# The gram products of a recommendation tower in strips of 32 instead of 64 columns

**Profile.** One profiled execution on the slowest core, in us unless ns is written; L12 is line 12 of the kernel. 1 busy time (PEld: TensorE's weight loads), 2 busy tenths in 40 slices (PEclk: granted clock), 3 DMA queues, 4 the chain that ended last, 5 costly groups with the idle time before them and its releaser, 6 DMA issues.

```text
span 106.1 us, 2520 instructions
## 1 busy us (share of the span) xinstructions
PE 99.6 (94%) x1017; PEld 84.5 (80%) x1017; DVE 70.6 (67%) x146; ACT 55.0 (52%) x100; POOL 65.2 (61%) x72
## 2 busy tenths in 40 slices
PE   5999997799999999999999999989999899998982
PEld 5965875487666777889998999979999799957970
DVE  4999999999999999946945193422465423375211
ACT  4465169970994795696918082450265324353020
POOL 2777777777777777777777777777777760000000
PEclk9999999999999999999999999999999999999999
DMA  2999999999974121112122122222122111000000
GB/s 44 338 375 390 372 292 341 235 318 335 362 213 182 49 53 49 49 48 59 51 49 56 49 56 49 57 65 57 49 49 56 49 49 25 6 0 0 6 0 1
DMA packets 6073, 12.96 MB, mean 122 GB/s; under 512 B 1951, under 2 KB 2719, under 8 KB 6062
## 3 DMA queue, kind: packets, MB, share of 16 engines
q1 hardware_dynamic: 3838, 8.27, 22.7%
q0 software_dynamic: 2080, 4.26, 15.3%
q10 hardware_dynamic: 144, 0.26, 1.2%
HBM read 12.79 MB, written 0.00 MB: 121 GB/s over the span
## 4 chain that ended last, share of the span: by engine, by line
PE 71%; DVE 17%; issue 3%; ACT 3%; DMA 3%; DVEq 0%
PE bank_a L342 15%; PE bank_m L383 11%; DVE hot_dve L510 9%; PE bank_a L303 9%; PE bank_a L305 7%; PE bank_m L394 7%; PE bank_t L322 5%; DVE table_lo L530 4%; PE bank_a L351 4%; PE bank_m L303 4%; DVE upper L519 4%; PE bank_m L375 3%; PE bank_m L305 3%; DMA id_rows<-in_onehot_ids 3%; PE bank_t L402 2%
## 5 line engine op out<-in xcount | busy, mean ns | idle before, releaser
L261 POOL DMA_INDIRECT x<-in_table,ids_sb x65 | 64.5, 992 | 21.0 <-issue 18.3
L510 DVE TENSOR_SCALAR hot_dve<-id_rows,row_id 128x1024 fp32r<-128x1024 int16 (+2 forms) x44 | 26.0, 641 | 0.3 <-DMA id_rows<-in_onehot_ids 0.3
L303 PE MATMUL bank_a<-hot_dve,table_hi 128*128 128x512 f32 x52 | 21.8, 419 | 1.2 <-DVE hot_dve L510 0.9
L305 PE MATMUL bank_a<-hot_dve,table_lo 128*128 128x512 f32 x52 | 20.4, 393 | 0.0
L500 DVE COPY gram<-bank_a 32x216 f32<-32x216 f32 (+1 forms) x24 | 10.8, 448 | 7.6 <-PE bank_a L342 7.2
L342 PE MATMUL bank_a<-xt 128*64 128x54 f32 x512 | 15.8, 223 | 0.0
L342 PEld LDWEIGHTS bank_a<-xt 128*64 128x64 f32 x512 | 15.3, 138 | 0.5 <-issue 0.2
L303 PEld LDWEIGHTS bank_a<-hot_dve,table_hi 128*128 128x128 f32 x52 | 9.8, 188 | 6.8 <-DVE hot_dve L510 4.6
L650 ACT COPY gram<-bank_a 32x216 f32<-32x216 f32 (+1 forms) x24 | 9.4, 390 | 9.1 <-PE bank_a L342 8.3
L671 ACT CAST table_hi<-upper 128x1024 fp32r<-128x1024 f32 (+2 forms) x10 | 10.2, 1030 | 5.6 <-DVE upper L519 5.5
L530 DVE TENSOR_TENSOR table_lo<-raw,upper 128x512 fp32r<-128x512 f32 (+1 forms) x18 | 12.4, 703 | 0.3
(11 more groups left out here) (50 smaller groups left out, 110.4 us busy)
## 6 DMA issues: line engine op xcount, KB each, us to landing
raw<-in_table SPq DMA_DIRECT2D x8, 512.0 KB, 7.0
x<-in_table,ids_sb POOLq DMA_INDIRECT x65, 2.7
id_rows<-in_onehot_ids SPq DMA_DIRECT2D x3, 256.0 KB, 8.3
w1p_sb<-in_w_pairs SPq DMA_DIRECT2D x1, 756.0 KB
raw<-in_table SPq DMA_DIRECT2D x1, 640.0 KB, 4.9
whole<-in_table SPq DMA_DIRECT2D x2, 256.0 KB, 4.3
w_sb<-in_w SPq DMA_DIRECT2D x1, 512.0 KB
id_rows<-in_onehot_ids ACTq DMA_DIRECT2D x1, 256.0 KB, 3.3
```

The source lines that it names most:

```text
L261: pool.indirect_dma_start(x[t % 2][:, s - min(K_OF[t % 2::2]), :], None, tables[f][:, :], bass.IndirectOffsetOnAxis(ap=ids_sb[:, t, f:f + ...
L303: pe.matmul(to, table_hi[(k - 1) % TABLE_RING][:, cols], hot[:, i * width:(i + 1) * width], start=(c == 0), stop=False)
L305: mm = pe.matmul(to, table_lo[(k - 1) % TABLE_RING][:, cols], hot[:, i * width:(i + 1) * width], start=False, stop=(c == CHUNKS[u] - 1))
L510: dve.tensor_scalar(hot_dve[n % RING_DVE][:, 0:width], id_rows[u][:, :], row_id[CHUNKS[u]][:, c:c + 1], None, ALU.is_equal).then_inc(hot_d ...
```

**Timings so far.**

| | before |
|---|---|
| device time, median of 3 | 108.03 us |
| profiled execution, its own time | 107.82 us |
| its span in the profile | 106.1 us |
| TensorE matmul busy | 99.6 us (94%) |
| TensorE weight load busy | 84.5 us (80%) |
| VectorE busy | 70.6 us (67%) |
| ScalarE busy | 55.0 us (52%) |
| GpSimd busy | 65.2 us (61%) |
| chain that ended last: TensorE / VectorE / ScalarE | 71% / 17% / 3% of the span |
| gram matmuls (L342) on that chain | 15% of the span |
| granted TensorE clock | 1.0 |

**Reference program.**

```python
e = jnp.stack([tbl_0[ids[:, 0]], ..., tbl_25[ids[:, 25]]], axis=1)      # 512 x 26 x 128
combined = jnp.concatenate([e, r_dense_x[:, None, :]], axis=1)          # 512 x 27 x 128
interact = jnp.einsum('bfd,bgd->bfg', combined, combined)
z = interact[:, _TRIU_I, _TRIU_J].reshape(512, -1)                      # 512 x 351
h = jnp.concatenate([z, r_dense_x], axis=1)
h = jnp.maximum(h @ W_top1 + b_top1, 0.0)                               # 479 -> 512
h = jnp.maximum(h @ W_top2 + b_top2, 0.0)                               # 512 -> 256
y = h @ W_top3                                                          # 256 -> 1
```

**Change tried.** In tiles 0 to 2 each sample has a matmul of its own: 32 weight columns against 27 moving ones, with the result in one of four strips of 32 partitions. A bank then holds only what counts, and one copy of 128 x 216 evicts it; VectorE takes banks 0 and 2, ScalarE 1 and 3. The number of matmuls for a tile is doubled, from 64 to 128. The gram of such a tile is made in two halves of two banks each, with other products between them; for tile 2 these include the transposes of the first two groups of tile 3. Tile 3 keeps pairs of samples, three pieces and strips (`move_last_gram` is the `move_gram` of before).

```diff
--- before.py
+++ after.py
@@ -48,8 +48,12 @@
 PAIR = 2
 FP = 32
 QUADS = 4
-
-GRAM_PIECES = [(0, 2), (2, 3), (3, 4)]
+LAST = TILES - 1
+
+GRAM_PIECES = [[(q, q + 1) for q in range(QUADS)] if t < LAST else [(0, 2), (2, 3), (3, 4)] for t in range(TILES)]
+PIECES_READY = [sum(len(p) for p in GRAM_PIECES[:t]) for t in range(TILES)]
+
+PIECES_MOVED = [2, 4, 6, 9]
 RQ = R // QUADS
 J = 3
 NI = SLOTS // J
@@ -323,30 +327,33 @@
                                           x[t % 2][:, s - min(K_OF[t % 2::2]), :], ident[:, :])
                     mm.then_inc(group_ready, 1)
 
-            def grams(t):
-
-                by_dve, by_act = groups_moved(group_count[t + 1])
-                pe.wait_ge(xt_dve, by_dve)
-                pe.wait_ge(xt_act, by_act)
-                pe.wait_ge(embedded, moved_for(t))
-                pe.wait_ge(dense_placed, 1)
-                pe.wait_ge(pads_ready, 1)
-                for q in range(QUADS):
+            def grams(t, quads):
+
+
+                if quads[0] == 0:
+                    by_dve, by_act = groups_moved(group_count[t + 1])
+                    pe.wait_ge(xt_dve, by_dve)
+                    pe.wait_ge(xt_act, by_act)
+                    pe.wait_ge(embedded, moved_for(t))
+                    pe.wait_ge(dense_placed, 1)
+                    pe.wait_ge(pads_ready, 1)
+                n = 1 if t < LAST else PAIR
+                for q in quads:
                     if q == 2 and t > 0:
 
                         pe.wait_ge(zt_dve, t)
                         pe.wait_ge(zt_act, t)
                     for r in range(RQ):
-                        for a in range(S // PAIR):
-                            p = S * (q * RQ + r) + PAIR * a
-                            mm = pe.matmul(bank_a[PAIR * FP * a:PAIR * FP * (a + 1), q, PAIR * SLOTS * r:PAIR * SLOTS * (r + 1)],
-                                           xt[:, t, p:p + PAIR, :], xt[:, t, p:p + PAIR, 0:SLOTS], start=True, stop=True)
-                    if q + 1 in [b for _, b in GRAM_PIECES]:
+                        for a in range(S // n):
+                            p = S * (q * RQ + r) + n * a
+                            mm = pe.matmul(bank_a[n * FP * a:n * FP * (a + 1), q, n * SLOTS * r:n * SLOTS * (r + 1)],
+                                           xt[:, t, p:p + n, :], xt[:, t, p:p + n, 0:SLOTS], start=True, stop=True)
+                    if q + 1 in [b for _, b in GRAM_PIECES[t]]:
                         mm.then_inc(gram_ready, 1)
 
             def fold(t):
-                pe.wait_ge(gram_dve, len(GRAM_PIECES) * (t + 1))
-                pe.wait_ge(gram_act, len(GRAM_PIECES) * (t + 1))
+                pe.wait_ge(gram_dve, PIECES_MOVED[t])
+                pe.wait_ge(gram_act, PIECES_MOVED[t])
                 for i in range(NI):
                     mm = pe.transpose(bank_a[0:J * R, i // GROUP, (i % GROUP) * P:(i % GROUP + 1) * P],
                                       gram[:, J * i:J * i + J, :], ident[:, :])
@@ -424,17 +431,23 @@
             look_up(4, range(CHUNKS[4]))
             turn_groups(1, range(0, 2))
 
-            grams(0)
-            look_up(5, range(CHUNKS[5]))
+            grams(0, (0, 1))
+            look_up(5, range(0, 5))
+            grams(0, (2, 3))
+            look_up(5, range(5, CHUNKS[5]))
             fold(0)
             turn_groups(1, range(2, 3))
             turn_pairs(0)
             turn_groups(1, range(3, GROUPS[1]))
-            for n in range(C1):
+
+            grams(1, (0, 1))
+            for n in range(C1 // 2):
                 layer_1_dense(0, n)
-
-            grams(1)
-            layer_1(0, False)
+                layer_1_pairs(0, n)
+            grams(1, (2, 3))
+            for n in range(C1 // 2, C1):
+                layer_1_dense(0, n)
+                layer_1_pairs(0, n)
             fold(1)
             layer_2(0, 0)
             layer_2(0, 1)
@@ -444,20 +457,22 @@
             turn_groups(2, range(3, GROUPS[2]))
             layer_2(1, 0)
 
-            grams(2)
+            grams(2, (0, 1))
             layer_2(1, 1)
-            fold(2)
+            turn_groups(3, range(0, 2))
+            grams(2, (2, 3))
             for n in range(C1):
                 layer_1_dense(2, n)
+            fold(2)
+            turn_groups(3, range(2, 3))
             turn_pairs(2)
-            turn_groups(3, range(0, 3))
             layer_1(2, False)
             turn_groups(3, range(3, 4))
             layer_2(2, 0)
             turn_groups(3, range(4, GROUPS[3]))
             layer_2(2, 1)
 
-            grams(3)
+            grams(3, range(QUADS))
             layer_3(0, TILES - 1)
             fold(3)
             for n in range(C1):
@@ -477,10 +492,16 @@
                     eng_copy(xt[:, t, :, slots[0]:slots[0] + len(slots)],
                              bank_t[:, n % 2, 0:len(slots) * P].rearrange("d (s p) -> d p s", p=P)).then_inc(done, 1)
 
-        def move_gram(eng, eng_copy, done, t, strips):
-
-            for n, (b, e) in enumerate(GRAM_PIECES):
-                eng.wait_ge(gram_ready, len(GRAM_PIECES) * t + n + 1)
+        def move_gram(eng, eng_copy, done, t, banks):
+            for q in banks:
+                eng.wait_ge(gram_ready, PIECES_READY[t] + q + 1)
+                eng_copy(gram[:, :, RQ * q:RQ * (q + 1)],
+                         bank_a[:, q, 0:RQ * SLOTS].rearrange("p (r g) -> p g r", g=SLOTS)).then_inc(done, 1)
+
+        def move_last_gram(eng, eng_copy, done, strips):
+
+            for n, (b, e) in enumerate(GRAM_PIECES[LAST]):
+                eng.wait_ge(gram_ready, PIECES_READY[LAST] + n + 1)
                 for strip in strips:
                     rows = slice(FP * strip, FP * (strip + 1))
                     src = bank_a[rows, b:e, 0:RQ * PAIR * SLOTS].rearrange("p b (r h g) -> p h b g r", h=PAIR, g=SLOTS)
@@ -610,14 +631,15 @@
             make_hot(5, range(0, 3))
             move_groups(dve, copy, xt_dve, 1, range(0, 2))
             make_hot(5, range(3, 5))
-            move_gram(dve, copy, gram_dve, 0, (0, 1))
+            move_gram(dve, copy, gram_dve, 0, (0,))
             make_hot(5, range(5, 9))
+            move_gram(dve, copy, gram_dve, 0, (2,))
             some_pairs(0)
             move_groups(dve, copy, xt_dve, 1, range(2, 3))
             move_zt(0)
             move_groups(dve, copy, xt_dve, 1, range(3, GROUPS[1]))
 
-            move_gram(dve, copy, gram_dve, 1, (0, 1))
+            move_gram(dve, copy, gram_dve, 1, (0, 2))
             move_h1(0)
             some_pairs(1)
             move_h2(0)
@@ -627,16 +649,18 @@
             move_groups(dve, copy, xt_dve, 2, range(3, GROUPS[2]))
             move_h2(1)
 
-            move_gram(dve, copy, gram_dve, 2, (0, 1))
+            move_gram(dve, copy, gram_dve, 2, (0,))
+            move_groups(dve, copy, xt_dve, 3, range(0, 2))
+            move_gram(dve, copy, gram_dve, 2, (2,))
             some_pairs(2)
+            move_groups(dve, copy, xt_dve, 3, range(2, 3))
             move_zt(2)
-            move_groups(dve, copy, xt_dve, 3, range(0, 3))
             move_h1(2)
             move_groups(dve, copy, xt_dve, 3, range(3, 4))
             move_h2(2)
             move_groups(dve, copy, xt_dve, 3, range(4, GROUPS[3]))
 
-            move_gram(dve, copy, gram_dve, 3, (0, 1))
+            move_last_gram(dve, copy, gram_dve, (0, 1))
             move_y(0, TILES - 1)
             some_pairs(3)
             move_zt(3)
@@ -733,15 +757,16 @@
             copy_upper(9)
             move_look_ups(4)
             make_hot(5)
-            move_gram(act, copy, gram_act, 0, (2, 3))
+            move_gram(act, copy, gram_act, 0, (1,))
             move_groups(act, copy, xt_act, 1, range(0, 2))
+            move_gram(act, copy, gram_act, 0, (3,))
             move_look_ups(5)
             other_pairs(0)
             move_groups(act, copy, xt_act, 1, range(2, 3))
             move_zt(0)
             move_groups(act, copy, xt_act, 1, range(3, GROUPS[1]))
 
-            move_gram(act, copy, gram_act, 1, (2, 3))
+            move_gram(act, copy, gram_act, 1, (1, 3))
             move_h1(0)
             other_pairs(1)
             move_h2(0)
@@ -750,16 +775,18 @@
             move_h1(1)
             move_groups(act, copy, xt_act, 2, range(3, GROUPS[2]))
 
-            move_gram(act, copy, gram_act, 2, (2, 3))
+            move_gram(act, copy, gram_act, 2, (1,))
             move_h2(1)
+            move_groups(act, copy, xt_act, 3, range(0, 2))
+            move_gram(act, copy, gram_act, 2, (3,))
             other_pairs(2)
+            move_groups(act, copy, xt_act, 3, range(2, 3))
             move_zt(2)
-            move_groups(act, copy, xt_act, 3, range(0, 3))
             move_h1(2)
             move_groups(act, copy, xt_act, 3, range(3, GROUPS[3]))
             move_h2(2)
 
-            move_gram(act, copy, gram_act, 3, (2, 3))
+            move_last_gram(act, copy, gram_act, (2, 3))
             other_pairs(3)
             move_zt(3)
             move_h1(3)
```

**Estimate beforehand.** The prediction took TensorE to bound the stretch where the change acts. Its terms, -1.7, -0.7 and +0.4 us, summed to -2.0 us, giving 106.0 us, range 104.3 to 112.5.

**Outcome.** New time over old: 1.0206, so slower.

The changed kernel takes 110.42 us, the median of 4 runs (110.01 to 111.67), against 108.03 us before. The ratio is 1.0206, with a 95% interval of 1.0184 to 1.0228: slower by 2.1%. A few executions, of which the one of 111.67 us is an example, ran at a lower granted clock (0.984 there) and are left out of the comparisons. The profiled execution took 110.45 us with a span of 108.7 us, 2.6 us longer than the span before.

A forecast was written before the change was run, and what follows sets the result against it.

The forecast's parts named there:

- TensorE bounds this part: Where the change acts, waits run through TensorE's products almost without a gap; faster evictions alone are worth little.
- The price of a narrow product: Grams of tiles 0 to 2: 12 to 14 ns per 32-column pair, about 3.3 us a tile against 3.88.
- The rival with 30.3 ns a pair whatever the width: Narrow grams: 7.8 us a tile, 11.6 us more, kernel 118.9 us; no chance of its own, slower overall 0.41.
- 20 ns a pair: Narrow grams: an intermediate price per pair of weight load and matmul, giving a kernel of about 110.8 us.
- three grams would therefore save 1.7 us: Grams of tiles 0 to 2: 3 x (3.3 - 3.88) = -1.7 us from cheaper narrow pairs.
- the new order would save 0.7 us: Around tile 2: two groups of transposes between the gram halves hide the 0.72 us copy they wait for, -0.7 us.
- other stops cost 0.4: Between gram halves: other stops add +0.4 us.

**Why the prediction was wrong.**

The forecast was 106.0 us, faster by 2 us; the kernel became slower by 2.4 us, 110.42 against 108.03 us. The main cause is the new order of TensorE's program: with it alone, and the wide products kept, the kernel took 110.12 us against 108.15. The narrow products gave nothing back, as gaps in TensorE's supply of instructions (1.33 us) used up what they saved.

**TensorE bounds this part: right.** The chain of before runs through TensorE almost without a gap from 57 us on, and although VectorE and ScalarE together lost 11 us of work, the time did not fall.

**The price of a narrow product: nearly right, somewhat too low.** I took 12 to 14 ns for a weight load and matmul of 32 columns, 3.3 us for the 256 pairs of a tile. A half of 128 pairs without a long gap takes 1.75 to 1.85 us in the changed kernel, 13.7 to 14.5 ns a pair; over all three grams, with the two long gaps taken out, it is 14.6 ns, 3.73 us a tile. The rival with 30.3 ns a pair whatever the width is refuted. The measured time lies close to the 110.8 us that the prediction gave for 20 ns a pair (its own terms make that about 111), but by chance, as the pairs were cheaper and the slowdown came mostly from the order. "TensorE: Matmul & The Clock Gate" of the Trainium skill, section "Wait — 56ns, not 53.3ns?", says that matmuls never start less than about 25 ns apart. The trace doesn't agree for products that take turns in four column strips, and the measurement decides.

**That three grams would therefore save 1.7 us: wrong; this term of the sum failed.** The grams of tiles 0 to 2 took 3.70, 5.30 and 3.52 us, 12.52 us in all, where three wide ones took 11.64: +0.88 us. Of the distance to -1.7 us, 1.25 us is the price of a pair (without the gaps the grams saved 0.45 us), and 1.33 us are gaps of 1.07 and 0.26 us in tile 1, in which TensorE waits for its own instructions, a term that the sum did not have. The instructions come in blocks of 256 (768 more instructions, three more packets on the instruction queue). A wide gram uses a block up in 3.9 us, a narrow one in 1.8 us, and every long gap ended 1.25 to 1.6 us after the end of a packet, which itself takes some 0.9 to 1.4 us. Where the 256 pairs of a tile stood in one burst, exactly 128 pairs, 256 instructions, stood between two such gaps. With 128 instructions that wait for what has long been reached put between the look-ups, so that the grams stand half a block later, and nothing else changed, both gaps were gone and the kernel took 109.26 us. "Runtime: NRT & Kernel Launch" of the Trainium skill, section "Instruction fetch mechanics", states the blocks of 256 instructions, and the packet count agrees; it also calls the fetch hidden by the pace of issue, and the 1.07 us gap shows that here it is not.

**That the new order would save 0.7 us, and other stops cost 0.4: wrong, and this is the main cause of the slowdown.** The new order with the wide products of before, alone (with a bank evicted at a time), took 110.12 us against 108.15 us: 1.97 us of the 2.4 us (ratio 1.0187, 1.0147 to 1.0226). I counted only the wait that the order hides, 0.78 us around an eviction into `xt` in tile 2, and even that was worth less: TensorE was transposing for the first half of it, and stood idle for only 0.36 us (TensorE before, by time: start us, us, what, idle before):

```profile
82.78 1.04 PE L322 MATMUL bank_t<-ident,x 128*128 128x128 f32 x8
84.18 0.66 PE L322 MATMUL bank_t<-ident,x 128*128 128x128 f32 x4 [0.36 <-ACT xt L650]
```

I didn't look for what the moved products had been covering:

- The dense part of layer 1 (0.89 us) stood between the last transposes and the gram of tile 1. Moved behind the gram's first half, it left a 0.78 us wait for the copy of those transposes. With the dense part alone put back the kernel took 109.49 us instead of 110.42.
- In tile 2 the dense part stood behind the fold, and three groups of transposes behind the transposed pairs. With the dense part and two groups moved ahead of the fold, and the third ahead of the transposed pairs, waits of 0.75 and 0.49 us appeared on the chain (TensorE idle for 0.22 and 0.50 us). With the dense part and the third group put back as well, both were gone in the trace, but a 0.51 us wait for the gram's last eviction took their place, and the time did not fall (109.56 us against 109.49).
- A wide gram in halves costs some 0.1 us more a half, and the first product behind each half about 0.2 us: 0.42 us for two records that otherwise take 0.22. With the wide products kept, what the new order cost beyond waits comes to 1.1 us in the profiles, where the prediction had put 0.4.

**The sum.** In the two profiles the span grew by 2.60 us. New waits on the chain less the hidden one are 0.78 + 0.75 + 0.49 - 0.78 = +1.24 us (by TensorE's idle time 0.80 + 0.22 + 0.50 - 0.36 = +1.16); instruction gaps +1.33 us; the grams without those gaps 11.19 - 11.64 = -0.45 us; the rest, +0.48 us, is what is left. One more slow first product in each of three tiles would make 0.6 us of it, an estimate from the 0.2 us above; no run separates it. The order and the width are not independent: with the narrow products in the order of before, each gram in one burst of 512 instructions, the kernel took 113.27 us, and the three grams had 5.02 us of instruction gaps. With halves and long products between them the gaps are 1.33 us, and the price of the halves is the order's. In the new order, narrow or wide made no difference that the intervals separate (1.0206 and 1.0187), as the narrow grams were 0.8 us shorter in tiles 0 and 2 and 1.2 us longer in tile 1.

What stays open is how TensorE's instruction blocks are asked for, and why a gap ends more than 1 us after the packet; only the times of packets and gaps were seen. Open too is what sets the 13.7 ns of a pair: in a kernel whose start was disturbed, two halves of 128 pairs took 1.25 and 1.46 us, 9.8 and 11.4 ns a pair, at the same granted clock of 1.0.

**What to carry to other kernels.**

Before products are moved, list for each what it covers where it stands now: a filler that hides a wait at its new place can expose a longer one at its old one (here 0.36 us of TensorE's idle time against 0.80). Price a wait by the idle time of the engine that bounds, not by the length of the copy on the chain. When a change multiplies small instructions, work out the time in which the engine uses up a block of them: where 256 lasted 1.8 us the supply ran dry, and long products between the bursts made it rarer, at a price. A gap called issue inside a burst of equal instructions is tested by shifting the stream by half a block with waits that are already met.

**What the runs showed that I had not expected.**

- Narrow matmuls in four column strips start 13.7 to 14.5 ns apart on average, wide ones in two strips 30.3 ns. So half a gram costs nearly the same either way: 1.75 to 1.85 us against 1.94.
- An instruction gap can differ in length with the same instructions ahead of it: 0.43 and 1.00 us in two kernels that are equal up to there, with packets that ended at 59.36 and 59.88 us.
- A one-column float32 matmul with 128 weight columns started every 0.21 us, so it is no cheap filler; 128 instructions of waits that were already met, between long products, cost nothing that the time shows.
